# Residual offsets summed apart, GpSimd adds the rotary halves, and a new order of the tail in a two-layer kernel on one Trainium2 core

### Which function is being tuned?

```python
def _layernorm(x, axis=-1, eps=1e-05):
    m = jnp.mean(x, axis=axis, keepdims=True)
    v = jnp.var(x, axis=axis, keepdims=True)
    return (x - m) / jnp.sqrt(v + eps)
...
        def _rope(t, pos):
            ang = pos[:, None].astype(jnp.float32) * inv_freq[None, :]
            cos = jnp.cos(ang)[None, :, None, :]
            sin = jnp.sin(ang)[None, :, None, :]
            t1, t2 = (t[..., :half], t[..., half:])
            return jnp.concatenate([t1 * cos - t2 * sin, t1 * sin + t2 * cos], axis=-1)
```

### What was edited?

The value added to x leaves its constant out: `add` is now x = y * rs + x in one VectorE instruction, straight from y (also from PSUM). The row's constant -mean*rs goes into a small tensor `total` (one number per token), summed over n1, n2 and n3. A constant per row changes neither the variance nor what `norm` makes of the sum, so it is wanted only at the end, where it comes in with n4's shift, or, for tiles 6 and 7, by ScalarE's `whole_row`. `shift` of n1, n2 and n3 and the buffer `z2` fall away. Groups may have any sizes: n2 has (4, 2, 2), n3 and n4 (2, 2, 2, 1, 1). GpSimd makes the final add of every rotary head; VectorE's products of head r wait for the add of head r - 2. TensorE projects the fifth head before it turns tiles 4 and 5. ScalarE moves the turned probabilities before the next exponential in the last steps. The tail after the loop has a new order on all engines, and `tern_bank` four banks.

```diff
+    def add(self, dve, t, y, x_in=None):
+        dve.wait_ge(self.root_s, self.g0 + self.group_of[t] + 1)
+        dve.scalar_tensor_tensor(out=self.x[:, t, :], in0=y, scalar=self.rs[:, t:t + 1],
+                                 in1=self.x[:, t, :] if x_in is None else x_in, op0=ALU.mult,
+                                 op1=ALU.add).then_inc(self.added_s, 1)
+        if t == self.tiles(self.group_of[t])[0]:
+            self.offset(dve, self.group_of[t])
...
+        out, done = (self.total, self.total_s) if self.first else (self.y_off, self.offset_s)
+        dve.scalar_tensor_tensor(out=out[:, gs], in0=self.mv[:, gs, 0], scalar=-1.0, in1=self.rs[:, gs], op0=ALU.mult,
+                                 op1=ALU.mult).then_inc(done, 1)
+        if not self.first:
+            dve.wait_ge(self.offset_s, self.g0 - self.unlisted + g + 1)
+            dve.wait_ge(self.total_s, self.g0)
+            dve.tensor_tensor(self.total[:, gs], self.total[:, gs], self.y_off[:, gs], ALU.add).then_inc(self.total_s, 1)
...
-                    for t in {2: (0, 1), 8: (2, 3)}.get(n, ()):
-                        n1.shift(act, t, acc[:, t, :], acc[:, t, :])
...
+            def rope_add(u, h):
+                if u >= HALVES or h >= OWN:
+                    return
+                r, b = OWN * u + h, u % B
+                pool.wait_ge(cosd, r + 1)
+                pool.wait_ge(sind, 2 * (r + 1))
+                pool.tensor_tensor(qk[:, h, b * S:(b + 1) * S], ra[:, r % 2, :], rb[:, r % 2, :], ALU.add).then_inc(roped, 1)
+
+            rope_add(0, 0)
+            rope_add(0, 1)
             n2.root(pool, 1)
+            n2.root(pool, 2)
+            rope_add(0, 2)
             n2.sum_root(pool, 1)
+            n2.sum_root(pool, 2)
+            rope_add(0, 3)
+            rope_add(0, 4)
+            for s in range(-1, STEPS):
                 j, t = s // NT, s % NT
+                u, items = ahead_items(s)
+                for h in items:
+                    rope_add(u, h)
+                if s >= 0 and t < 4:
...
-                if n in (3, 4):
-                    for t in (2 * n - 2, 2 * n - 1):
+                if n in (4, 5):
+                    for t in (2 * n - 4, 2 * n - 3):
                         n2.turn(pe, t, n2_bank(t))
...
+            n3.turn(pe, 4, n3_bank(4))
+            n3.turn(pe, 5, n3_bank(5))
+            n3.turn(pe, 6, n3_bank(6))
+            linear(4)
+            linear(5)
+            n3.turn(pe, 7, n3_bank(7))
+            linear(6)
+            linear(7)
...
                 dve.wait_ge(proj, r + 1)
+                if r >= 2:
+                    dve.wait_ge(roped, r - 1)
...
+            for g in (1, 2):
+                for t in n2.tiles(g):
+                    dve.wait_ge(y_mm, t + 1)
+                    n2.moments(dve, t, down_out(t))
+                n2.variance(dve, g)
+            rope(0, 2)
             for t in range(BT_, NT):
+                n2.add(dve, t, down_out(t))
                 n2.sum_moments(dve, t)
+                if t == BT_ + 1:
+                    n2.sum_variance(dve, 1)
+                if t == BT_ + 2:
+                    n2.sum_offset(dve, 1)
+            n2.sum_variance(dve, 2)
             rope(0, 3)
+            n2.sum_offset(dve, 2)
...
+            n3.sum_offset(dve, 3)
+            n3.low(dve, 4, xh, xl, n3_bank(4))
+            n3.low(dve, 5, xh, xl, n3_bank(5))
+            n3.sum_offset(dve, 4)
+            spread_out(2)
+            spread_out(3)
             n4.variance(dve, 1)
+            n3.low(dve, 6, xh, xl, n3_bank(6))
+            spread_out(4)
+            last_offset(1)
+            n3.low(dve, 7, xh, xl, n3_bank(7))
+            spread_out(5)
             n4.variance(dve, 2)
+            spread_out(6)
             n4.variance(dve, 3)
+            last_offset(2)
+            centred(6)
+            spread_out(7)
+            n4.variance(dve, 4)
+            last_add(6)
+            centred(7)
+            last_add(7)
...
+                if s >= LAST_ITEMS:
+                    if s < STEPS:
+                        move(s)
+                    if s + 1 < STEPS:
+                        exponential(s + 1)
+                else:
                     exponential(s + 1)
+                    if s >= 0:
+                        move(s)
```

More of the change, by code:

```diff
@@ L1273, in mamba_block, with in_groups @@
     return acc_s, BT_ * Q
+def in_groups(*sizes):
+    return [list(range(sum(sizes[:g]), sum(sizes[:g + 1]))) for g in range(len(sizes))]
 def decode_steps():
@@ L1297 @@
 class Residual:
[L1301 to L1305, removed]
+    SIGNALS = ("moments", "mean", "variance", "root", "offset", "offsets_added", "added", "sum_moments", "sum_mean", "sum_variance", "sum_root",
+               "sum_offset", "normed", "turned", "high", "low")
@@ L1306, in __init__ @@
+    def __init__(self, k, name, ctx, x, groups, turned=True, after=None, side="left", beside=None):
+        self.k, self.x, self.groups = k, x, groups
         self.t0 = after.t0 + NT if after else 0
-        self.g0 = after.g0 + NT // after.group if after else 0
+        self.g0 = after.g0 + len(after.groups) if after else 0
+        self.group_of = {t: g for g, ts in enumerate(groups) for t in ts}
         self.sems = after.sems if after else [k.sem(f"{name}_{n}") if turned or i < 7 else None
@@ L1317, in tiles, with span @@
+        self.off = self.var if turned else sb("off", [P, NT])
+        self.first = beside is None
+        self.total = sb("total", [P, NT]) if self.first else beside.total
+        self.unlisted = len(groups) if self.first else beside.unlisted
+        self.y_off = None if self.first else sb("y_off", [P, NT])
     def tiles(self, g):
-        return range(g * self.group, (g + 1) * self.group)
+        return self.groups[g]
+    def span(self, g):
+        return slice(self.groups[g][0], self.groups[g][-1] + 1)
@@ L1325, in variance @@
     def variance(self, dve, g):
-        ts = self.tiles(g)
+        ts, gs = self.tiles(g), self.span(g)
         for t in ts:
@@ L1359, in sum_variance @@
     def sum_variance(self, dve, g):
-        ts = self.tiles(g)
+        ts, gs = self.tiles(g), self.span(g)
+        dve.wait_ge(self.total_s, self.g0 + g + 1)
         for t in ts:
@@ L1448, in second_half @@
     norms = [n1]
[L1449 to L1450 removed]
+    for name, sizes in (("n2", (BT_, 2, 2)), ("n3", (2, 2, 2, 1, 1)), ("n4", (2, 2, 2, 1, 1))):
+        norms.append(Residual(k, name, whole, x, in_groups(*sizes), name != "n4", norms[-1] if name != "n4" else None, "right", norms[-1]))
     _, n2, n3, n4 = norms
     n2.xn = n3.xn = xn
+    total = n1.total
     q_in = [k.sem("q_in0"), k.sem("q_in1")]
@@ L2006, in _ @@
                         linear(t)
-            for g in (2, 3):
-                for t in n3.tiles(g):
-                    n3.turn(pe, t, n3_bank(t))
-                for t in n3.tiles(g):
-                    linear(t)
+            n3.turn(pe, 4, n3_bank(4))
[6 more added lines that the diff above has]
+            linear(7)
         @block.vector
@@ L2139, in _ @@
                         n3.sum_offset(dve, g - 1)
-                    if g == 2:
-                        for t in n3.tiles(0):
-                            spread_out(t)
-                        n4.variance(dve, 0)
-                if s > TAIL and s % 2 != TAIL % 2:
-                    n3.offset(dve, g)
+                if s == TAIL + 4:
+                    for t in n3.tiles(0):
+                        spread_out(t)
+                    n4.variance(dve, 0)
+                if s in (TAIL + 1, TAIL + 3, TAIL + 5):
                     for t in n3.tiles(g):
```

253 lines of the change are left out of this document (108 added, 145 removed).

### What does the profiler show before the change?

One profiled execution on the slowest core, in us unless ns is written; L12 is line 12 of the kernel. 1 busy time (PEld: TensorE's weight loads), 2 busy tenths in 40 slices (PEclk: granted clock), 3 DMA queues, 4 the chain that ended last, 5 costly groups with the idle time before them and its releaser, 6 DMA issues.

```text
span 2705.0 us, 37896 instructions
## 1 busy us (share of the span) xinstructions
PE 2557.9 (95%) x13359; PEld 2051.7 (76%) x13359; DVE 2026.2 (75%) x2883; ACT 1758.5 (65%) x3539; POOL 1061.3 (39%) x710
## 2 busy tenths in 40 slices
PE   6999999999999999999999997899989999999996
PEld 5677787787777777777777775688768888888874
DVE  4777877877877877877877879644588778787777
ACT  4767667667667667657657667997455555555554
POOL 2645645645645645645645642000421011101102
PEclk9999999999999999999999998999999999999998
DMA  5334334334434434424424423442110111101000
GB/s 170 117 100 135 115 98 136 118 96 135 119 95 139 116 94 138 119 92 139 118 92 139 118 95 98 140 117 63 72 39 1 40 40 39 40 1 39 16 1 32
DMA packets 168907, 244.07 MB, mean 90 GB/s; under 512 B 47633, under 2 KB 115345, under 8 KB 158353
## 3 DMA queue, kind: packets, MB, share of 16 engines
q1 hardware_dynamic: 168720, 241.65, 29.1%
HBM read 236.36 MB, written 5.24 MB: 89 GB/s over the span
## 4 chain that ended last, share of the span: by engine, by line
PE 75%; DVE 13%; issue 4%; POOL 4%; ACT 3%; DMA 0%; DVEq 0%; SPq 0%; POOLq 0%; ACTq 0%
PE mb L92 12%; PE mb L94 11%; PE mb L93 11%; PE bank L92 7%; PE bank L94 7%; PE bank L93 7%; PE pair L1931 3%; PE mb L589 3%; PE mb L601 3%; DVE tmp L961 2%; PE mb L611 2%; POOL uT L881 2%; DVE hs L989 2%; PE bank L1942 2%; PE mb L469 1%
## 5 line engine op out<-in xcount | busy, mean ns | idle before, releaser
L859 POOL TENSOR_TENSOR in_wl<-ring,in_wh 128x512 fp32r<-128x512 f32 x288 | 426.5, 1482 | 592.5 <-ACT in_wh L643 591.8
L92 PE MATMUL mb<-xh,in_wh 128*128 128x512 f32 x1152 | 479.2, 416 | 3.6 <-POOL in_wl L859 1.8
L961 DVE SCALAR_TENSOR_TENSOR tmp<-mb,cw,tmp 128x511 f32<-128x511 f32 (+2 forms) x480 | 357.4, 747 | 140.0 <-ACT tmp L767 128.1
L93 PE MATMUL mb<-xl,in_wh 128*128 128x512 f32 x1152 | 456.1, 396 | 0.0
L94 PE MATMUL mb<-xh,in_wl 128*128 128x512 f32 x1152 | 455.8, 396 | 0.0
L653 ACT ACTIVATE mix<-mix,msmall 128x128 f32<-128x128 f32 x1024 | 306.9, 393 | 50.2 <-DMA mix<-row_decays 50.2
L767 ACT ACTIVATE tmp<-mb,cw 128x512 f32<-128x512 f32 x160 | 124.7, 779 | 270.2 <-PE mb L94 270.2
L92 PEld LDWEIGHTS mb<-xh,in_wh 128*128 128x128 f32 x1152 | 218.0, 189 | 57.5 <-issue 14.8
L94 PEld LDWEIGHTS mb<-xh,in_wl 128*128 128x128 f32 x1152 | 217.1, 188 | 52.0
L93 PEld LDWEIGHTS mb<-xl,in_wh 128*128 128x128 f32 x1152 | 217.8, 189 | 46.7 <-issue 4.1
L2218 ACT ACTIVATE sc<-sc,nb 128x256 f32<-128x256 f32 (+1 forms) x256 | 120.4, 473 | 161.1 <-DVE nb L2059 161.1
(11 more groups left out here) (263 smaller groups left out, 5986.5 us busy)
## 6 DMA issues: line engine op xcount, KB each, us to landing
ring<-in_w_in SPq DMA_DIRECT2D x288, 256.0 KB, 3.9
mix<-row_decays SPq DMA_DIRECT2D x64, 1024.0 KB, 6.4
tmp<-exp_rows SPq DMA_DIRECT2D x96, 256.0 KB, 3.9
wraw<-in_w_out SPq DMA_DIRECT2D x64, 256.0 KB, 4.8
wqkv<-in_w_qkv SPq DMA_DIRECT2D x8, 1536.0 KB, 6.6
q<-in_codes SPq DMA_DIRECT2D x14, 768.0 KB, 6.5
am<-in_scales SPq DMA_DIRECT2D x28, 384.0 KB, 5.1
wo<-in_w_o SPq DMA_DIRECT2D x8, 1024.0 KB, 5.1
```

The source lines that it names most:

```text
L92: pe.matmul(out, lh, rh, start=start, stop=False)
L93: pe.matmul(out, lh, rl, start=False, stop=False)
L859: pool.tensor_tensor(wl[:, it % 2, :], ring[:, it % RING, :], plain(wh[:, it % 2, :]), ALU.subtract).then_inc(w_low, 1)
L961: ins = dve.scalar_tensor_tensor(out=tmp[:, n % TMP, a:], in0=step_bank[n % 4][:, 0:512 - a], scalar=cw[:, n, TAPS - 1 - a:TAPS - a], in1= ...
```

### What were the times without the change?

| | us |
|---|---|
| three timed runs | 2704.64, 2706.49, 2707.02 |
| their median | 2706.49 |
| the profiled execution: its own time | 2706.73 |
| its span in the profile | 2705.0 |
| TensorE busy in the span | 2557.9 (95%) |
| VectorE busy | 2026.2 (75%) |
| ScalarE busy | 1758.5 (65%) |
| GpSimd busy | 1061.3 (39%) |

### Faster or slower?

The edit saved 0.51% of the run time.

The changed kernel takes 2692.0 us (median of six runs, 2689.7 to 2693.3) beside 2705.6 us for the kernel before in the same group: ratio 0.9949, 95% interval 0.9936 to 0.9961. Run once more later (five runs) it took 2692.9, ratio 0.9952 (0.9940 to 0.9965). The forecast was 2694.0.

The account below looks back on a forecast made before the run. TensorE was taken to bound attention's loop, gains coming only from three stretches where it idles. Terms -2.4 - 1.85 - 4.6 + 0.2 + 0 - 4.0 = -12.65 took 2706.73 to 2694.1, called 2694.0 us (2687.5 to 2702).

Parts of the forecast that it names:

- What bounds the kernel: Attention's loop, 2040 to 2600 us: TensorE is full, so work leaving VectorE there brings nothing by itself.
- the three stretches: First mixer's end, second batch with attention's start, and tail: TensorE idles 28, 19 and 32 us; only there can it pay.
- First mixer's end: 1600 to 1720 us: without ScalarE's shift, VectorE's tenth tap loses its wait; -2.4 us (0 to -3).
- First batch: First batch of n2: ScalarE's two shifts go, so normalised tiles come sooner; -1.85 us (0.5 to 2.5 gained).
- Second batch: Second residual's later tiles: pairs and item 4's earlier projection split TensorE's wait; -4.6 us (-2.5 to -6).
- Attention's first steps: Attention's start: the wait for VectorE goes but GpSimd's in-order queue delays the first output; +0.2 us (-2 to +3).
- its output ends at 2016.3 against 2015.4 before: +0.95: Attention's first output: GpSimd's add, weight parts and output parts end at 2015.5, where TensorE would be ready at 2010.3.
- the later wait of 0.7: Attention's first steps: a later TensorE wait of 0.7 us for VectorE's `ol` was to go.
- Steady loop: Attention's loop: GpSimd's longer queue still has 0.7 us of cover before TensorE needs its parts; 0 us.
- Tail: From 2600 us: ScalarE's shift waits go and VectorE ends 4.7 us sooner; taken as -4.0 us (-1.5 to -6).
- the transfer out follows within 2.7 in both: Kernel's end: the output transfer was to follow VectorE's end within 2.7 us, before and after the change.
- Lock: VectorE operations with two SBUF inputs and GpSimd operations exclude each other; 2.0 and 1.5 us of holds in the tail.

Follow-up runs that it names:

- e3: Changed kernel with the 70 rotary sums of the steady loop back on VectorE, GpSimd keeping the first ten: 2692.6 us, ratio 0.9950.
- e1: Changed kernel with ScalarE's hand-over put back in the mixer's residual and the second residual's first batch: 2698.8 us, ratio 0.9970.
- e11: Changed kernel with n2's second batch as one group of four and the old order of turns: first turn there 3.47 us later (one profile).
- e5: Changed kernel with GpSimd computing each rotary sum from the second group of heads on three times: 2704.8 us, ratio 0.9991.
- c1: Changed kernel with two GpSimd orders mended (query weight rests before rotary sums; tile 4's sum before the last root): 2688.9 us, ratio 0.9929.
- c2: Changed kernel with both GpSimd queue orders mended and tile 6's transfer out ahead of tile 5's: 2689.6 us, ratio 0.9941.
- e8: Changed kernel with n2's second batch in one group of four tiles instead of two pairs: first turn there 3.49 us later (one profile).
- e9: Changed kernel with TensorE's turns ahead of item 4's and the values' projections again: first turn of values 1.28 us later (one profile).
- e2: Changed kernel with all 80 rotary sums back on VectorE from GpSimd: 2692.2 us, ratio 0.9946.

### Why was the prediction right, and where it was not?

The time came 2.0 us under the forecast, for which the unchanged start would do alone. That the total lies so near is in part luck: the stretches for which a gain was forecast gave 11.6 us where the sum has 12.65, and the 2.7 us of the start and of T to G, which the sum doesn't have, came on top. By its steps:

- **What bounds the kernel.** Right: nothing came from the loop (e3), all from the three stretches.
- **First mixer's end, -2.4.** Measured -2.34, of which e1 shows 2.16 to be the hand-over. T to G fell by a further 0.91; that stretch wavers by 3 us, so none of it is given to the change.
- **First batch, -1.85.** Measured -2.01, 1.81 by e1. The forecast gave it to ScalarE's queue; in e1 most of it is operations of VectorE held beside GpSimd's, and the wait for ScalarE 0.56. The place and the size were right, the reason only in part.
- **Second batch, -4.6.** The mechanism held: two waits (3.09 and 1.12 where the forecast said 3.5 and 1.6), item 4 between them, and e11 brings the loss back. The size was off: -3.91 at V and -3.97 at the first scores. Where TensorE's clock came back sooner (e3 and e5, 49.2 us, six slow products) it is -5.4, and the kernel before had only five slow ones: at like clock the gain is the larger figure. The forecast had this clock in its bounds (-2.5 to -6).
- **Attention's first steps, +0.2.** Measured -0.28. The step "its output ends at 2016.3 against 2015.4 before: +0.95" came near: from the first scores to the end of the first output it is 33.60 us against 32.88, so +0.72, in which the wait of 2.19 behind VectorE is gone and GpSimd's queue costs 2.5 (c1). Behind it 0.94 came back where the forecast had the later wait of 0.7 (it was 0.74).
- **Steady loop, 0.** Right, with a cover of 0.82 (e5) where 0.7 was read.
- **Tail, -4.0.** This is the term that was mis-sized: -3.06. VectorE's end moved by 5.3 (forecast 4.7), but the step "the transfer out follows within 2.7 in both" failed, with the 0.7 that I took off for it. From VectorE's end to the end it is 4.91, as GpSimd's last two sums wait behind a root that isn't ready until 2682.98, end 1.12 after VectorE, and three transfers follow. c1 takes 1.63 of it away, c2 2.32, to 2.59 us, which is the 2.67 of before.
- **Lock.** The forecast has 2.0 and 1.5 us of holds in the tail. From 2668 us on three operations of VectorE are long beside a GpSimd sum, by 0.9, 1.0 and 0.9 us: the two small ones below, which take 0.15 elsewhere, and the last one (1.65 instead of 0.75, and 1.65 again in c1).

```profile
2668.55 1.08 DVE L1376 SCALAR_TENSOR_TENSOR n_var<-n_mv,n_rs 128x1 f32<-128x1 f32 x1
2679.52 1.18 DVE L2122 TENSOR_TENSOR n_off<-n_off,n_total 128x2 f32<-128x2 f32 x1
```

### What carries over to other kernels?

When a step is moved to an idle engine, write out that engine's whole queue around the first place that needs its results: here a cover of 0.8 us held in every group of the loop, while the same queue cost 2.5 us at the start, and a swap of two independent pieces won that back. Price parts in the order in which they will stand: the pairs were worth some 2.2 us at V with the new order of the turns (e8 against e3) and 3.7 with the old one (e11 against e9), and with the hand-over back the new tail was no faster than the old. When a run undoes a part of a change, ask what else it brings back: e1's plain sums brought holds as well as a wait. For effects of 1 to 5 us in 2700, compare stretches between operations that both traces share; medians of totals could not tell e2, e3 and the changed kernel apart.

### What did the runs show that was not expected?

- **TensorE's clock after a wait varies between executions of one code.** Granted clock in stretches of 4 us around the first turn, first in the changed kernel, then in e3, where the same turn comes at 1957.12 instead of 1961.44 (columns as in the earlier trace rows):

```profile
1957.00:1961.00 4.00, 1.34 (x6) 0.75 (x4) 3.90 (x12) 0.43 (x1) 0.70 (x1) 0.91 0.00 0
1961.00:1965.00 4.00, 2.44 (x9) 2.07 (x10) 3.84 (x10) 2.07 (x4) 1.17 (x2) 0.50 0.01 2
1965.00:1969.00 4.00, 4.00 (x11) 3.03 (x11) 2.84 (x5) 1.61 (x3) 1.00 (x2) 0.50 0.00 0
```

```profile
1957.00:1961.00 4.00, 2.74 (x10) 2.28 (x11) 3.74 (x9) 2.07 (x4) 1.48 (x2) 0.50 0.01 2
1961.00:1965.00 4.00, 4.00 (x17) 3.21 (x17) 2.67 (x4) 1.73 (x4) 1.00 (x2) 0.74 0.00 0
```

  After the same wait of 3.1 us TensorE ran at 1.2 GHz through the turn and twelve products in one and through the turn and six products in the other; D to V is 1.5 us shorter for it. In the tail c1 and c2 fell to 1.2 GHz after a wait of 2.9 us (granted 0.55 over 2 us), where the changed kernel's first profile stayed at 1.00 after 2.50.
- **The start wanders.** 1593 to 1604 us to the same operation M in the unchanged mixer.
- **A lock in the restored code.** In e1 a plain sum of two SBUF tiles took 1.76 us beside GpSimd's weight rest; in the changed kernel the fused sums read PSUM there. The Trainium skill (SBUF — State Buffer, section SBUF: two separate sides) has a vector operation with two SBUF inputs and a GpSimd operation exclude each other; the rows agree. VectorE in e1, and GpSimd:

```profile
1911.79 0.68 DVE L1735 TENSOR_TENSOR hl<-h_second,hh 128x512 fp32r<-128x512 f32 x1
1912.38 1.76 DVE L1355 TENSOR_TENSOR x<-x,n_shifted 128x512 f32<-128x512 f32 x1
...
1916.11 1.71 DVE L1735 TENSOR_TENSOR hl<-h_second,hh 128x512 fp32r<-128x512 f32 x1
...
1912.12 1.48 POOL L1800 TENSOR_TENSOR wdl<-wd,wdh 128x512 fp32r<-128x512 f32 x1 [2.43 <-ACT wdh L2345]
```
